# Later softmax steps in layer 0 and a new spacing of the expert steps in layer 1

## The diff under test

In layer 0 the subtraction on VectorE comes one slot later, the exponential, the products with the values, the copy of the context and the three turns after it two slots later, and the loop has two slots more. The mix into layer 1 and the tenth expert step come one slot later. Where the maxima and the turns share a bank, two waits are set to the new order. In layer 1, h stands two slots earlier, the projection out one later, y one earlier, and ScalarE forms the sigmoid ahead of the gate's bias instead of behind it.

```diff
-AT_MAX, AT_SUB, AT_EXP, AT_PV, AT_EVAC = 4, 9, 8, 9, 12
-AT_NATURAL, AT_BACK, AT_OUT = 17, 19, 21
+AT_MAX, AT_SUB, AT_EXP, AT_PV, AT_EVAC = 4, 10, 10, 11, 14
+AT_NATURAL, AT_BACK, AT_OUT = 19, 21, 23
 NSLOT0 = (NU - 2) * T + AT_OUT + 1
-AT_MIX = 39
+AT_MIX = 40
...
-FFN_AT = {**LOOP_AT, 35: 8, 37: 9}
+FFN_AT = {**LOOP_AT, 35: 8, 38: 9}
...
-EXPERT_AT = {e: (a, a + 1, a + 4, a + 5, a + 7) for e, a in enumerate((0, 6, 11, 17, 22, 28, 33, 39))}
+EXPERT_AT = {e: (a, a + 1, a + 2, a + 6, a + 6) for e, a in enumerate((0, 6, 11, 17, 22, 28, 33, 39))}
...
             def max_transpose(b, v):
                 pe.wait_ge(m1_ready, due(m1_ready, b, v + 1))
                 if v >= 4 and v % 2 == 0:
-                    pe.wait_ge(ct_ready, due(ct_ready, b, (v - 4) // 2 + 1))
+                    pe.wait_ge(cn_ready, due(cn_ready, b, (v - 4) // 2 + 1))
...
             def back(b, c):
                 pe.wait_ge(cn_ready, due(cn_ready, b, c + 1))
+                pe.wait_ge(m2_ready, due(m2_ready, b, min(2 * c + 5, NU)))
...
                     A(TH[:, :], bank(B_H), ACT.Tanh, scale=0.5, bias=hb1[:, e:e + 1]).then_inc(th1_r, 1)
+                    act.wait_ge(th1_r, due(th1_r, b, 3 + e))
+                    if e:
+                        act.wait_ge(he_r, due(he_r, b, e))
+                    A(AA[:, :], TH[:, :], ACT.Identity, scale=0.5, bias=halfc).then_inc(sig1_r, 1)
                     if e >= 2:
                         act.wait_ge(y_c, due(y_c, b, e - 1))
                     elif e == 0:
                         act.wait_ge(fo1_ps, due(fo1_ps, b, 1))
                     A(C3[e % 2], bank(B_U), ACT.Identity, bias=w("b3", e, 1)).then_inc(c3_r, 1)
-                    act.wait_ge(th1_r, due(th1_r, b, 3 + e))
-                    if e:
-                        act.wait_ge(he_r, due(he_r, b, e))
-                    A(AA[:, :], TH[:, :], ACT.Identity, scale=0.5, bias=halfc).then_inc(sig1_r, 1)
```

## The program it belongs to

```python
# layer 0 attention, 16 heads of 8: content and relative-position scores
scores = (q @ k.T + einsum(q, rel_pos)) / sqrt(8)
local  = softmax(scores) @ v
glob   = (sigma_q @ M) / (sigma_q @ z + 1e-6)
s      = (gate * local + (1 - gate) * glob) @ Wo.T + bo
# layer 0 experts: 8 of width 256 (top 2) and a shared one
f = sum_e silu(xn @ w1[e]) * (xn @ w2[e]) @ w3[e] * weight[e] + shared
# layer 1 attention: causal softmax over 8 + 8 cosine and sine products
# layer 1 experts: 8 of width 128 (top 2), xs = xn * weight[e]
h  = silu(xs @ w1[e].T + b1[e])
x2 = h @ w2[e].T + b2[e]
x3 = xs @ w3[e].T + b3[e]
y += x2 * x3 * mask[e]
```

## Baseline

| what | value |
|---|---|
| median time | 1181.0 us |
| the profiled execution: its time, its span | 1185.78 us, 1184.0 us |
| TensorE matmul busy | 870.9 us (74%) |
| VectorE busy | 738.5 us (62%) |
| ScalarE busy | 578.5 us (49%) |
| GpSimd busy | 427.7 us (36%) |
| chain that ended last, by engine | PE 43%, DVE 26%, ACT 11%, issue 9%, DMA 5%, POOL 4% |

### One profiled run, no edit

The page is one execution under the profiler, slowest core; times in us unless marked ns, Lnnn a source line. Parts: engine busy times, 40 slices in busy tenths (PEclk is TensorE's granted clock), DMA queues, the critical chain, the costliest instruction groups (busy, mean ns, idle before and its releaser), DMA issues.

```text
span 1184.0 us, 27731 instructions
## 1 busy us (share of the span) xinstructions
PE 870.9 (74%) x11832; PEld 553.8 (47%) x11832; DVE 738.5 (62%) x1373; ACT 578.5 (49%) x942; POOL 427.7 (36%) x259
## 2 busy tenths in 40 slices
PE   3978986497787898568677798658778678554676
PEld 1566763253345675225335676325333567322233
DVE  6867685766545686666653868566652677563651
ACT  3225772632363776442254677263235477360254
POOL 5105563034321756022531466204341086501430
PEclk8988997799998999778998999779999887676899
DMA  7901110194023111069004121009502311009000
GB/s 273 251 2 38 56 39 19 56 318 151 2 56 82 48 57 38 1 198 309 20 2 108 47 66 39 19 12 316 188 2 56 82 66 57 20 16 310 33 2 9
DMA packets 52411, 102.60 MB, mean 87 GB/s; under 512 B 6216, under 2 KB 40152, under 8 KB 48424
## 3 DMA queue, kind: packets, MB, share of 16 engines
q1 hardware_dynamic: 52288, 100.83, 28.4%
HBM read 70.95 MB, written 29.87 MB: 85 GB/s over the span
## 4 chain that ended last, share of the span: by engine, by line
PE 43%; DVE 26%; ACT 11%; issue 9%; DMA 5%; POOL 4%; SPq 1%; DVEq 0%; ACTq 0%; POOLq 0%
DVE R L1511 4%; PE PS L665 4%; PE PS L645 4%; PE PS L650 4%; POOL RG L532 4%; PE PS L732 3%; PE PS L894 3%; PE PS L827 3%; PE PS L812 3%; DVE M L1663 3%; ACT RG L1252 2%; PE PS L725 2%; DMA QR<-d_e 2%; DVE FB L1351 2%; DVE FB L1348 2%
## 5 line engine op out<-in xcount | busy, mean ns | idle before, releaser
L532 POOL TENSOR_TENSOR RG<-RG,MB 128x1024 f32<-128x1024 f32 x96 | 227.8, 2402 | 166.4 <-DMA MB<-d_m 139.1
L1511 DVE TRANSPOSE_TENSOR_REDUCE R<-RG 128x32 f32<-128x1024 f32 x128 | 158.2, 1240 | 91.6 <-ACT RG L1149 89.6
L1149 ACT ACTIVATE RG<-PS 128x512 f32<-128x512 f32 x256 | 145.9, 601 | 107.7 <-PE PS L732 82.9
L1663 DVE TENSOR_REDUCE M<-PS 128x1 f32<-128x512 f32 (+3 forms) x176 | 108.5, 638 | 110.7 <-PE PS L847 110.3
L1107 ACT ACTIVATE RG<-RG 128x1024 f32<-128x1024 f32 x128 | 134.5, 1061 | 22.0 <-POOL RG L532 21.7
L725 PE MATMUL PS<-QBD,KS 128*128 128x64 bf16 x2048 | 104.0, 201 | 13.9 <-DMA QR<-d_e 11.9
L767 PE MATMUL PS<-RG,VP 128*32 128x64 f32 x4096 | 89.7, 233 | 31.0 <-ACT RG L1107 30.8
L1252 ACT ACTIVATE RG<-PS 128x384 f32<-128x384 f32 (+1 forms) x192 | 89.5, 543 | 45.5 <-PE PS L880 44.9
L725 PEld LDWEIGHTS PS<-QBD,KS 128*128 128x128 bf16 x2048 | 89.6, 103 | 38.4 <-issue 29.8
L732 PE MATMUL PS<-QR,ET 128*128 128x32 bf16 x2560 | 105.1, 194 | 0.0
L1195 ACT ACTIVATE TH<-PS,hb 128x512 f32<-128x512 f32 x32 | 22.0, 687 | 164.6 <-PE PS L817 164.6
(11 more groups left out here) (246 smaller groups left out, 1581.9 us busy)
## 6 DMA issues: line engine op xcount, KB each, us to landing
MB<-d_m SPq DMA_DIRECT2D x32, 512.0 KB, 3.7
MB<-d_w SPq DMA_DIRECT2D x16, 512.0 KB, 4.5
RG<-d_w SPq DMA_DIRECT2D x16, 512.0 KB, 12.3
d_c<-RG SPq DMA_DIRECT2D x28, 256.0 KB, 4.6
KS<-d_k SPq DMA_DIRECT2D x16, 384.0 KB, 5.8
QR<-d_e SPq DMA_DIRECT2D x8, 768.0 KB, 8.4
KS<-d_c SPq DMA_DIRECT2D x8, 768.0 KB, 8.6
QR<-d_c SPq DMA_DIRECT2D x8, 768.0 KB, 9.5
```

What stands on the lines that cost most here:

```text
L532: nc.gpsimd.tensor_tensor(tile, tile, MB[:, u % 2, :], ALU.subtract).then_inc(sub_pool, 1)
L1149: A(tile[:, :, g * NQ:(g + 1) * NQ], bank(B_S + n % NSB).rearrange("p (h q) -> p h q", h=H), ACT.Copy).then_inc(sc_copied, 1)
L1511: V.tensor_reduce(R1[:, kb, :], tile.rearrange("p (a c) -> p a c", c=32), AX.X, ALU.max, apply_transpose=True).then_inc(red_done, 1)
L1663: V.tensor_reduce(M1[:, :].rearrange("p (h t) -> p h t", t=T)[:, h0:h0 + heads, tile], bank(bank1(i), heads * width).rearrange("p (a k) -> ...
```

## A guess before measuring

TensorE was taken to set the pace, so only its own idle time could be gained. The terms, 24 + 10 - 4 = 30 us, were taken as 28 us off 1181.0, giving 1153 us, range 1133 to 1175 us.

## Measured

Run time went up by 5.4%.

The changed kernel takes 1246.4 us (median of four, 1241.8 to 1251.9) against 1181.6 us for the kernel before on the same chip: a ratio of 1.0545, 95% interval 1.0495 to 1.0595. It is slower by about 65 us; the profiled execution's span went from 1184.0 to 1240.0 us, 56 us more.

The account below looks back on a forecast made before the run.

Parts of the forecast that it names:

- The step on layer 0, the products' wait: Layer 0: two slots more remove nearly all of the products' 30.8 us wait for the exponential; a third counted, 10 us gained.
- The step on the maxima's turn: Layer 0: the turn of the maxima, which already waited 13.7 us for VectorE, may wait for the divided context: 4 us lost.
- The step on layer 1: Layer 1: the projection's 39.2 us wait for h should go, part comes back; 6 us a batch, 24 us in all gained.
- The rival: VectorE, stalled on layer 1's sigmoid and doing layer 0 subtraction and expert work in one slot, delivers maxima late: about 1190 us; slower 0.08.

## Afterwards

### Why the prediction was wrong

A gain of 28 us was forecast (1153 us, with a small chance of a slower kernel) and a loss of 65 us came.

**The main cause.** The later slots put VectorE's subtraction and the turn of the context into the time of GpSimd's three subtractions more often, and three VectorE operations are held up there: the subtraction, the multiplication of 16 reciprocals by the gate, and the sum with the global part of the attention. Counted from the starts and ends in the trace, the multiplication by the gate began inside one of GpSimd's subtractions 0 times of 16 before and 11 of 16 after; it took 0.23 us outside and 1.17 us on average inside. VectorE's own subtraction began inside 12 times of 32 before and 22 after, with 1.2 us outside and 2.3 us inside. Late VectorE means late results for a TensorE step that stands in program order ahead of the next scores, the turn of the unit's maxima: it waited 21.0 us before and 71.9 us after.

The loss lies in layer 0 of the first three batches, which together became 65.1 us longer from the first score of layer 0 to that of layer 1 (561.5 to 626.6 us); layer 1 became 8.8 us shorter. With GpSimd's subtractions cut to a sixteenth of their columns, and every step at the changed slot, the three operations had nearly their usual times, the kernel took 1191.7 us instead of 1246.4, and the three batches 587.9 us: some 39 of the 65 us are the hold-up. With the turn's two operations reading PSUM and nothing else changed, the kernel took 1216.4 us.

The other 26 us stayed with nothing held up. They went only when the subtraction was also back in its old slot: with that and the turn's operations reading PSUM, but the turns, exponential and products still two slots later, the three batches took 559.2 us and the kernel 1169.5, 1.5% less than the kernel before. In its new slot the subtraction stands right ahead of VectorE's work on the next batch's experts, in the same slot; in its old one it stands a slot earlier. That this order is what costs the 26 us is argued and not shown, and the two shares are estimates, since the cut also makes GpSimd's tiles ready sooner. GpSimd's own subtractions became slower as well (227.8 to 247.2 us in all), but the exponential waited less for them (21.7 to 7.0 us), so the time wasn't lost there.

The Trainium skill, in SBUF — State Buffer, section "Who interferes with whom", says that a VectorE instruction with two inputs in SBUF contends with a GpSimd instruction that reads SBUF. The trace agrees: the sum of two tiles in SBUF took up to 2.08 us instead of 0.29, and the multiplication with one operand in PSUM 0.29 us every time. For VectorE's two-port modes, which a `tensor_scalar` like the multiplication by the gate can enter if its operands meet the conditions, the same section of the Trainium skill says "Whoever issues first gets the shared pair for the whole instruction; the other fully blocks". The trace agrees with the blocking (each of the 11 held-up multiplications ended 0.03 us after the GpSimd instruction in which it began); whether the multiplication ran in such a mode no run here shows.

**The step on layer 0, the products' wait.** The prediction said that two slots more would remove nearly all of the 30.8 us in which the products with the values wait for the exponential, and counted 10 us of gain. The wait is 30.7 us after. Exponential and products both moved, from 8 and 9 to 10 and 11, so the distance between them stayed one slot. What did shrink is the exponential's own wait for GpSimd, 21.7 to 7.0 us, and that did not bring the products forward.

**The step on the maxima's turn.** A loss of 4 us was counted for the turn of the maxima waiting for the divided context. This is the term that broke the sum: that wait is 36.9 us, and all waits of the turn grew by 51 us. The mechanism named was there, but its size had no working, and a few us can only be right if VectorE's operations keep their old durations whatever GpSimd does at that moment, and come no later for the subtraction's new place. The order of turns and maxima in their bank isn't the cause by itself: with the turns put behind the maxima the wait for the divided context was gone, the maxima came late instead, and the kernel took 1249.2 us.

**The clock.** In the second batch's score loop the granted TensorE clock fell from a mean of 0.92 to 0.85, that is, more of it was spent at the lower level of 1.2 GHz, and the same ten expert products took 967 instead of 634 ns each. With the subtraction back and the turn's operations reading PSUM the clock is 0.93 and the products are at 634 ns again. TensorE's busy time over the four loops was some 302 us before and 314 us after. No run held the clock fixed, so its share of the loss is not separated from the waits that go with it.

**The step on layer 1.** The gain forecast there, 24 us from a wait of 39.2 us for an expert's h, was right in its mechanism and too large: the stretch from the first to the last score of layer 1 became 8.8 us shorter over the four batches. The wait for h fell to 11.5 us, as thought, but what comes back, put at 15 us (39.2 less 24), measured 23.8: the score banks wait 33.9 us for VectorE's maxima where they waited 10.1. VectorE now waits 17.1 us for the sigmoid and 19.0 us for the projection that y needs, which stands in the same slot; the second of these was left out of the sum.

**The rival.** The way to a slower kernel was described as VectorE late with its maxima, because of a wait for the sigmoid in layer 1 and of subtraction and expert work in one slot in layer 0, at 1190 us. The place in layer 0 was right, and is the likely source of the 26 us that were left without any hold-up; the price left out that the work itself would take longer. Layer 1 didn't lose. That the kernel with GpSimd cut came to 1191.7 us, near this figure, is luck: its fourth batch gained 14.6 us from the cut.

### What to carry to other kernels

Before a VectorE step is moved, look at what GpSimd does at the new place: an operation that takes two tiles from SBUF, or here the small multiplication by the gate, takes a quarter of a microsecond alone and took one or two there, and everything behind it in VectorE's order is late too. Look also at what then stands behind it in its own engine's order. Here an operand kept in PSUM avoided the hold-up: the sum then took 0.29 us each time. When two steps move by the same number of slots, the wait between them has not been loosened; count distances between a step and what it waits for, not slots.

### What was not expected of the hardware

A held-up operation on VectorE ends a fixed time after the one GpSimd subtraction in which it began: 1.08 us for the subtraction (22 of 22 in the changed kernel), 0.15 us for the sum (6 of 6), 0.03 us for the multiplication by the gate (11 of 11). It doesn't wait for all three of GpSimd's subtractions. So the price is the rest of one GpSimd instruction, which takes 2.37 us (median), and hardly depends on the size of the operation: the multiplication by the gate on 128x16 elements lost up to 1.3 us, the sum on 128x128 up to 1.8 us, the subtraction on 128x1024 up to 2.1 us. The next such operation can wait anew. One exception was seen: with the subtraction back in its old slot, a multiplication that began 0.08 us before the end of one GpSimd subtraction also waited through the next, 2.42 us in all.

The transposing maximum, one operand in SBUF of 128x1024, kept its time (minimum 1190, maximum 1248 ns of 128) through all of this, and so did the products and copies that read PSUM. Working on SBUF alone is thus not enough to be held up. GpSimd loses as well: where a held-up subtraction of VectorE had gone in between, its next one took 3.33 to 3.37 us (20 places), and its subtractions took 227.8 us in all before and 247.2 us after.

```profile
L532 POOL TENSOR_TENSOR RG<-RG,MB 128x1024 f32<-128x1024 f32 x96 | 247.2, 2605 | 207.5 <-DMA MB<-d_m 180.6
```

The waits are not additive either: against the changed kernel, putting the subtraction back alone gave some 37 us, letting the turn's operations read PSUM alone some 30 us, and both together 77 us.
